# The second mixture's products in f32: fp16 halves of weights, rows and hidden values taken out

**Profile.** How to read it: one execution, slowest core, us unless ns; L and a number is a source line. 1 busy time by engine, 2 the same in 40 slices (tenths; PEclk the granted TensorE clock), 3 DMA queues, 4 the chain that set the end, 5 groups by cost and what they waited for, 6 DMA issues and landing times.

```text
span 562.2 us, 9142 instructions
## 1 busy us (share of the span) xinstructions
PE 394.8 (70%) x3252; PEld 266.2 (47%) x3252; DVE 354.0 (63%) x886; ACT 195.4 (35%) x397; POOL 236.9 (42%) x215
## 2 busy tenths in 40 slices
PE   1469899998957674139999999940047686686687
PEld 1346676776845453115555555520023452453455
DVE  5877967977686736483332332315869779769754
ACT  4015444545533442202222222220017236245252
POOL 5768765867492944167882211027224030000000
PEclk9979999999988876559999999995559688688799
DMA  7685646457260200512332121011101000000000
GB/s 233 193 263 165 231 150 196 164 169 259 91 194 2 94 19 1 178 37 85 114 110 70 39 57 48 21 47 56 37 1 38 0 20 1 1 20 1 1 20 20
DMA packets 39675, 48.40 MB, mean 86 GB/s; under 512 B 3056, under 2 KB 31600, under 8 KB 39632
## 3 DMA queue, kind: packets, MB, share of 16 engines
q1 hardware_dynamic: 37760, 42.70, 23.2%
q0 software_dynamic: 1872, 5.11, 3.3%
HBM read 34.31 MB, written 13.50 MB: 85 GB/s over the span
## 4 chain that ended last, share of the span: by engine, by line
PE 44%; DVE 37%; issue 7%; DMA 4%; ACT 3%; POOL 3%; SPq 1%; DVEq 0%; ACTq 0%; POOLq 0%
DVE nmx L894 5%; PE dve_b L1355 4%; DVE work L876 3%; DVE we L1275 3%; PE act_b L1593 3%; DVE we L1223 3%; PE act_b L1614 3%; PE act_b L1355 2%; PE act_b L1410 2%; PE act_b L1412 2%; PE act_b L1429 2%; PE act_b L1595 2%; PE act_b L1594 2%; PE dve_b L1384 2%; PE act_b L1616 2%
## 5 line engine op out<-in xcount | busy, mean ns | idle before, releaser
L1142 DVE TENSOR_TENSOR probs<-turn_b,probs 128x512 f16<-128x512 f32 x23 | 15.9, 691 | 81.1 <-ACT probs L759 81.1
L894 DVE TENSOR_REDUCE nmx<-dve_b 128x2 bf16<-128x512 f32 (+1 forms) x96 | 59.9, 678 | 5.6 <-PE dve_b L1385 5.4
L618 POOL TENSOR_TENSOR krstd<-kvar,const 128x2 f32<-128x2 f32 x8 | 5.7, 708 | 117.7 <-DVE kvar L1236 103.8
L673 ACT ACTIVATE probs<-act_b 128x512 f32<-128x512 f32 x96 | 50.8, 602 | 11.0 <-PE act_b L1414 10.8
L520 POOL TENSOR_TENSOR we<-stage,we 128x1024 f16<-128x1024 f32 x24 | 51.7, 2156 | 2.0
L1384 PE MATMUL dve_b<-region 128*128 128x128 f16 (+1 forms) x256 | 38.1, 258 | 15.9 <-DMA region<-stack_rows 12.0
L595 POOL DMA_INDIRECT vcols<-token_rows,index x23 | 23.3, 1015 | 55.6 <-PE turn_b L1580 38.8
L1412 PE MATMUL act_b<-nmR,pick 128*128 128x256 bf16 (+1 forms) x256 | 38.7, 255 | 0.0
L1410 PE MATMUL act_b<-region 128*128 128x256 f16 (+1 forms) x128 | 38.5, 342 | 0.3 <-ACT probs L673 0.3
L517 POOL TENSOR_SCALAR we<-stage 128x1024 f16<-128x1024 f32 x24 | 25.1, 1047 | 26.3 <-DMA stage<-in_weights 26.3
L518 POOL TENSOR_SCALAR stage<-stage 128x1024 f32<-128x1024 f32 (+2 forms) x36 | 35.2, 978 | 0.0
(11 more groups left out here) (234 smaller groups left out, 1137.9 us busy)
## 6 DMA issues: line engine op xcount, KB each, us to landing
stage<-in_weights SPq DMA_DIRECT2D x24, 512.0 KB, 5.1
stage<-in_weights SPq DMA_DIRECT2D x11, 384.0 KB, 3.7
stack_rows<-misc SPq DMA_DIRECT2D x8, 512.0 KB, 3.1
stack_rows<-misc SPq DMA_DIRECT2D x16, 256.0 KB, 3.4
region<-stack_rows SPq DMA_DIRECT2D x16, 256.0 KB, 2.8
region<-stack_rows SPq DMA_DIRECT2D x32, 128.0 KB, 3.2
expert_rows<-probs SPq DMA_DIRECT2D x23, 128.0 KB, 1.8
xres<-in_x SPq DMA_DIRECT2D x4, 256.0 KB, 6.5
```

The costliest lines, as they stand in the source:

```text
L673: act.activation(probs[:, k % 6, :], act_b(name)[:], ACT.Exp, scale=SCORE_DOWN).then_inc(act_used.sem, 1)
L894: dve.tensor_reduce(nmx[h][:, t, h0:h0 + nh], dve_b(name)[:].rearrange("p (h n) -> p h n", h=nh), X, ALU.max, negate=True).then_inc(dve_us ...
```

**Starting point.**

| what | value |
|---|---|
| time, median of 3 | 564.14 us (562.96 to 564.5) |
| profiled execution: time / span | 563.97 us / 562.2 us |
| mean granted TensorE clock | 0.866 of full |
| TensorE busy | 394.8 us (70%), 3252 matmuls |
| VectorE busy | 354.0 us (63%) |
| ScalarE busy | 195.4 us (35%) |
| GpSimd busy | 236.9 us (42%) |
| chain that ended last | TensorE 44%, VectorE 37%, issue 7%, DMA 4% |

**Reference program.**

```python
def _wkv(w, u, k, v):            # k = layernorm(x), v = ctx
    def step(carry, kv_t):
        p, q, o = carry
        kt, vt = kv_t
        no = jnp.maximum(o, u + kt)
        A = jnp.exp(o - no)
        E = jnp.exp(u + kt - no)
        y = (A * p + E * vt) / (A * q + E)
        ...
x = x + _wkv(...)

def _L1_ffn_ref(x, gate_w, w1, w2, w3, ws1, ws2, ws3):   # 8 experts and a shared one, 128 hidden
    xf = x.reshape(-1, dim)
    scores = jax.nn.sigmoid(xf @ gate_w.T)
    top_scores, sel_idx = jax.lax.top_k(scores, 2)
    routed = jnp.zeros_like(xf)
    for k in range(2):
        xs = xf * top_scores[:, k][:, None]
        h1 = jnp.einsum('td,ehd->teh', xs, w1)
        h3 = jnp.einsum('td,ehd->teh', xs, w3)
        h = jax.nn.silu(h1) * h3
        onehot = jax.nn.one_hot(sel_idx[:, k], 8)
        routed = routed + jnp.einsum('teh,te,edh->td', h, onehot, w2)
    shared = jax.nn.silu(xf @ ws1.T) * (xf @ ws3.T) @ ws2.T
    return (shared + routed).reshape(bs, slen, dim)
x = x + _L1_ffn_ref(layernorm(x), ...)
```

**Patch.** The second mixture's weights are loaded as f32 straight into `region`, without staging and splits, and its router weights into a small tile `w_gate`. Each of its three-matmul groups becomes one f32 matmul, the router's four become one. The turned rows and hidden values stay f32: one ScalarE copy from PSUM each, no low half on VectorE; their banks move from the `turn_b` ring to the `act_b` ring. The scale factors of the fp16 form (64 and 16) go.

```diff
-UNITS += [("b", 768 * k, 768) for k in range(9)]
+B_PARTS = 9
...
-            act += [f"mg{old}{t}{i}" for t in range(TT) for i in range(3)]
-            turn += [f"m{old}00", f"m{old}01"]
+            act += [f"{a}{old}{i}" for a, i in (("mg", "00"), ("mg", "01"), ("mg", "02"), ("mg", "10"), ("m", "00"), ("m", "01"), ("mg", "11"),
+                                                ("m", "02"), ("mg", "12"), ("m", "10"), ("m", "11"), ("m", "12"))]
...
-            turn.append(f"x4{new}")
+            act.append(f"x4{new}")
...
+        wb = region[:].bitcast(F32)
+        w_gate = sb("w_gate", [P, DC * EXPERTS])
...
-                if u < len(UNITS):
-                    load_unit(u)
-                    u += 1
+                if k < B_PARTS:
+                    n = B_COLS // B_PARTS
+                    sp.dma_start(wb[:, k * n:(k + 1) * n], w_d[:, B_FIRST + k * n:B_FIRST + (k + 1) * n]).then_inc(b_loaded, 16)
...
             for k in range(3, BLOCKS):
-                if E_UNITS + k - 3 < len(UNITS):
-                    split(E_UNITS + k - 3)
                 gather(k)
...
-                act.activation(backs[b].m16[:, t, 0, e0:e0 + n, :], turn_b(name)[:, 0:n * P].rearrange("p (e n) -> p e n", e=n), ACT.Copy)\
-                    .then_inc(back_highs.sem, 1)
+                act.activation(backs[b].m[:, t, e0:e0 + n, :], act_b(name)[:, 0:n * P].rearrange("p (e n) -> p e n", e=n), ACT.Copy)\
+                    .then_inc(act_used.sem, 1)
...
-            def turned_low(b):
-                dve.wait_ge(back_highs.sem, back_highs.at(f"x4{b}"))
-                dve.scalar_tensor_tensor(backs[b].x4T[:, 1], turn_b(f"x4{b}")[:].rearrange("p (c n) -> p c n", c=DC), A_UP, backs[b].x4T[:, 0],
-                                         ALU.mult, ALU.subtract).then_inc(turn_used.sem, 1)
...
-            def hidden_halves(b, t, c):
-                e0, n = CHUNKS1[c]
-                name = f"m{b}{t}{c}"
-                m16 = backs[b].m16
-                dve.wait_ge(back_highs.sem, back_highs.at(name))
-                dve.tensor_tensor(m16[:, t, 1, e0:e0 + n, :], turn_b(name)[:, 0:n * P].rearrange("p (e n) -> p e n", e=n),
-                                  m16[:, t, 0, e0:e0 + n, :], ALU.subtract).then_inc(turn_used.sem, 1)
...
+            def product(out, terms):
+                for i, (l, r) in enumerate(terms):
+                    ins = pe.matmul(out, l, r, start=(i == 0), stop=(i == len(terms) - 1))
+                return ins
...
-                    split_product(bank(name)[:, 0:n * P], [(rows_pair(backs[b].x4T, d, t), b_pair(off + d * NE1 * HID1 + e0 * P, n * P)) for d in range(DC)])\
-                        .then_inc(bank.filled.sem, 1)
+                    product(bank(name)[:, 0:n * P], [(backs[b].x4T[:, d, t * P:(t + 1) * P], wb[:, off + d * NE1 * HID1 + e0 * P:off + d * NE1 * HID1 + (e0 + n) * P])
+                                                     for d in range(DC)]).then_inc(bank.filled.sem, 1)
...
-                        pe.matmul(out, high_h, w_high, start=(e == 0), stop=False)
-                        pe.matmul(out, high_h, w_low, start=False, stop=False)
-                        ins = pe.matmul(out, low_h, w_high, start=False, stop=(e == NE1 - 1))
+                        ins = pe.matmul(out, backs[b].m[:, t, e, :], wb[:, W2 + e * DIM:W2 + (e + 1) * DIM], start=(e == 0), stop=(e == NE1 - 1))
```

More of the change, by code:

```diff
@@ L53 @@
 E_UNITS = len(UNITS)
-UNITS += [("b", 768 * k, 768) for k in range(9)]
-FIRST_COL = {"a": 0, "e": A_COLS, "b": A_COLS + E_COLS}
+B_PARTS = 9
+FIRST_COL = {"a": 0, "e": A_COLS}
+B_FIRST = A_COLS + E_COLS
 W_COLS = A_COLS + E_COLS + B_COLS
@@ L172, in ring_events @@
         if c:
-            turn += [f"m{old}{n}" for n in ("02", "10", "11", "12")]
             dve.append(f"mu{old}12")
         if new < BATCH:
-            turn.append(f"x4{new}")
+            act.append(f"x4{new}")
             dve.append(f"yT{new}1")
@@ L213, in kernel_body @@
         region = sb("region", [P, 2 * B_COLS], F16)
-        wb = [region[:, s * B_COLS:(s + 1) * B_COLS] for s in range(2)]
-        w_at = {"a": wa, "e": we, "b": wb}
+        wb = region[:].bitcast(F32)
+        w_gate = sb("w_gate", [P, DC * EXPERTS])
+        w_at = {"a": wa, "e": we}
         stage = [sb(f"stage{s}", [P, E0]) for s in range(STAGES)]
@@ L321, in __init__ @@
                 self.h1 = a[:, 2308:4612].rearrange("p (t n) -> p t n", t=TT)
-                self.m16 = a[:, 4612:6916].bitcast(F16).rearrange("p (t s e n) -> p t s e n", t=TT, s=2, e=NE1)
-                self.x4T = a[:, 6916:7428].bitcast(F16).rearrange("p (s c n) -> p s c n", s=2, c=DC)
+                self.m = a[:, 4612:6916].rearrange("p (t e n) -> p t e n", t=TT, e=NE1)
+                self.x4T = a[:, 6916:7428].rearrange("p (c n) -> p c n", c=DC)
                 self.x4n = a[:, 7428:7940].rearrange("p (t n) -> p t n", t=TT)
@@ L394, in kernel_body @@
         v_loaded = sem("v_loaded")
+        gate_loaded = sem("gate_loaded")
+        b_loaded = sem("b_loaded")
         y_gathered = [sem(f"y_gathered{b}") for b in batches]
@@ L401, in kernel_body @@
         wkv_exp = signal("wkv_exp", [f"{b}{c}" for b in batches for c in range(DC)])
-        back_highs = signal("back_highs", [n for c in range(BATCH + 1) for n in
-                                           [f"m{c - 1}{t}{i}" for t in range(TT) for i in range(3)] * (c > 0) + [f"x4{c}"] * (c < BATCH)])
         back_exp = signal("back_exp", batches)
@@ L456, in _ @@
                 load_x(b)
+            sp.dma_start(w_gate[:], w_d[:, A_GW:A_GW + DC * EXPERTS]).then_inc(gate_loaded, 16)
             unit = A_UNITS
@@ L481, in _ @@
             assert unit == split_by == E_UNITS
-            for u in range(E_UNITS, E_UNITS + STAGES):
-                load_unit(u)
             sp.wait_ge(turn_filled.sem, turn_filled.at(f"ot{INST - 1}1"))
@@ L488, in _ @@
                 sp.dma_start(vT[b][:], ctxT_d[b:b + 1].rearrange("o (c p) t -> p (o c) t", p=P)).then_inc(v_loaded, 16)
-            u = E_UNITS + STAGES
             for k in range(BLOCKS):
@@ L794, in back_gate @@
                 for e in range(e0, e0 + n):
-                    s = s12[:, t, e:e + 1] if e < EXPERTS else PROD_DOWN
+                    s = s12[:, t, e:e + 1] if e < EXPERTS else 1.0
                     r = slice((e - e0) * P, (e - e0 + 1) * P)
@@ L802, in back_hidden @@
                 name = f"m{b}{t}{c}"
-                act.wait_ge(turn_filled.sem, turn_filled.at(name))
-                act.activation(backs[b].m16[:, t, 0, e0:e0 + n, :], turn_b(name)[:, 0:n * P].rearrange("p (e n) -> p e n", e=n), ACT.Copy)\
-                    .then_inc(back_highs.sem, 1)
+                act.wait_ge(act_filled.sem, act_filled.at(name))
+                act.activation(backs[b].m[:, t, e0:e0 + n, :], act_b(name)[:, 0:n * P].rearrange("p (e n) -> p e n", e=n), ACT.Copy)\
+                    .then_inc(act_used.sem, 1)
             def back_turned(b):
-                act.wait_ge(turn_filled.sem, turn_filled.at(f"x4{b}"))
-                act.activation(backs[b].x4T[:, 0], turn_b(f"x4{b}")[:].rearrange("p (c n) -> p c n", c=DC), ACT.Copy, scale=A_UP).then_inc(back_highs.sem, 1)
+                act.wait_ge(act_filled.sem, act_filled.at(f"x4{b}"))
+                act.activation(backs[b].x4T, act_b(f"x4{b}")[:].rearrange("p (c n) -> p c n", c=DC), ACT.Copy).then_inc(act_used.sem, 1)
             for c in range(BATCH + 1):
@@ L1240, in last_rows @@
                 normed(backs[b].x4n, backs[b].x, 1).then_inc(back_rows.sem, 1)
-            def turned_low(b):
-                dve.wait_ge(back_highs.sem, back_highs.at(f"x4{b}"))
-                dve.scalar_tensor_tensor(backs[b].x4T[:, 1], turn_b(f"x4{b}")[:].rearrange("p (c n) -> p c n", c=DC), A_UP, backs[b].x4T[:, 0],
-                                         ALU.mult, ALU.subtract).then_inc(turn_used.sem, 1)
             def back_logits(b):
                 dve.wait_ge(dve_filled.sem, dve_filled.at(f"gl{b}"))
-                dve.tensor_scalar(klgx[:], dve_b(f"gl{b}")[:, 0:TT * EXPERTS].rearrange("p (t e) -> p t e", t=TT), PROD_DOWN, None,
-                                  ALU.mult).then_inc(dve_used.sem, 1)
+                dve.tensor_copy(klgx[:], dve_b(f"gl{b}")[:, 0:TT * EXPERTS].rearrange("p (t e) -> p t e", t=TT)).then_inc(dve_used.sem, 1)
             def back_scores(b):
@@ L1259, in back_scores @@
                     dve.wait_ge(act_used.sem, act_used.at(f"mg{b - 1}12"))
-                dve.tensor_scalar(s12[:], klg[:], PROD_DOWN, None, ALU.mult).then_inc(scores_ready.sem, 1)
+                dve.tensor_copy(s12[:], klg[:]).then_inc(scores_ready.sem, 1)
                 top2(klg)
@@ L1263, in back_scores @@
                 wait()
-                done(dve.scalar_tensor_tensor(sm[:], klg[:], H_UP * PROD_DOWN, hot[:, 0], ALU.mult, ALU.mult))
+                done(dve.tensor_tensor(sm[:], klg[:], hot[:, 0], ALU.mult))
                 wait()
@@ L1272, in back_up @@
                 for e in range(e0, e0 + n):
```

(63 more changed lines are left out.)

**Predicted.** It took the three overlapping passes as mostly bound by VectorE's chain and the last by TensorE. Last pass +5.7, three passes -3.9, turned low of pass 0 -0.7 summed to +1.1 us: 565.0 us, range 556 to 572.

**Outcome.** New time over old: 1.0156, so slower.

The changed kernel takes 573.0 us, the median of four runs (571.62 to 574.59), against 564.32 us for the kernel before beside it. The ratio is 1.0156, with a 95% interval of 1.0117 to 1.0196: slower by 1.6%, or 8.7 us, which is clear of the noise and under 2%. The profiled execution took 571.91 us, with a span of 570.1 us against 562.2.

The account below looks back on a forecast made before the run.

Parts of the forecast that it names:

- its net of -1.3 us for each of passes 1 to 3: Three passes overlapping scan and mixture: 2.7 us less VectorE work against 1.4 more down product, about -1.3 each, -3.9 in all.
- An f32 product costs four f16 passes: Gate or up product on TensorE: two f32 matmuls replace six f16 ones, 1.72 us against 1.29, a third more.
- The last pass grows by 5.7 us, less 0.7 for the low half of the turned rows: Last pass, TensorE's: a third more on about 17.3 us of products, +5.7; the turned low of pass 0 gives -0.7.
- GpSimd's splits bring nothing: Expert blocks: nine GpSimd splits leave, but TensorE is saturated there, so no gain.
- The low halves of hidden values are worth 2.0 us a pass on VectorE: VectorE's chain in each overlapping pass: two low halves at 516.57 (1.28 us) and one at 527.20 (0.69) go.
- The low half of the turned rows is worth 0.7 us more a pass, and nothing else changes before the first scan: VectorE's chain at 537.80: the turned low goes, 0.70 us a pass; no other term was summed for that stretch.
- The down product that holds the turnaround grows by 1.4 us a pass: Down product at 532.1 to 536.7: at its mixed clock 4.6 us becomes 5.5 to 6.5, +1.4.
- The slow side that the prediction named: TensorE idles longer, down product wholly at half clock, 7.7 us; each turnaround loses 1.7 us more than summed; time 570.

**Why the prediction was wrong: the longer products hold back the scan's keys.**

The change is slower by 8.7 us (573.0 against 564.3; ratio 1.0156) because an f32 product on TensorE costs a third more than the three f16 matmuls it replaces, and this outweighs the work that VectorE loses. With the products left in f16 and the rest of the change on VectorE and in the PSUM rings in place (low halves of rows and hidden values left out) the kernel took 559.1 us, ratio 0.9881: the f32 products cost 14 to 15.5 us, the rest of the change gave back 6. In the profiled executions the last pass grew by 5.5 us. In passes 1 to 3 the down products, which end each pass and hold up the next, added 5.0 us in all, the stretch before the pass's first scan added 2.1, and the removed VectorE work took off 5.5. The part ahead of the first pass added 0.85.

The prediction was 565.0 us, with 556 to 572. The step that failed is its net of -1.3 us for each of passes 1 to 3, -3.9 in all: they gave +1.6. Its steps:

- **An f32 product costs four f16 passes: right.** It was priced at 1.72 us; in the trace after, gate and up products start 1.72 us apart, where six f16 matmuls took 1.29. The Trainium skill, FP8 and Floating Point Precision, section TensorE Precision Notes, has true FP32 as four passes (high and low parts, all four products); the trace agrees.
- **The last pass grows by 5.7 us, less 0.7 for the low half of the turned rows, which VectorE no longer makes at a pass's end: right.** It went from 23.05 to 28.51 us at full clock, +5.5 where the sum has +5.0.
- **GpSimd's splits bring nothing: right.** The expert blocks keep their pace of 5.3 us each with 30 us less GpSimd work beside them.
- **The low halves of hidden values are worth 2.0 us a pass on VectorE: about right.** The pair of low halves gave 1.2 us (predicted 1.28) in each pass, the one after the second scan 0.5 to 0.8 (0.69).
- **The low half of the turned rows is worth 0.7 us more a pass, and nothing else changes before the first scan: wrong, and the largest miss.** The stretch runs from the turn of the normalised rows to the scan's first instruction. The prediction had it 2.1 us shorter over the three passes; it came out 2.1 us longer. The longer products in it were priced at nothing. TensorE works its queue in order, and the scan needs the turned keys, which stand behind four gate and up products: 6.9 us where they were 5.2, and a router of eight 8-column f32 records that takes 1.03 us where sixteen f16 ones took 0.56. VectorE waited 1.44, 0.59 and 1.69 us for the keys. With that turn moved ahead of the second pair the stretch fell from 12.35, 9.64 and 9.65 us to 11.38, 8.98 and 7.89, and the kernel to 567.1 us, ratio 1.0031. With f16 products and the keys in their old place it took 9.27, 8.98 and 7.90 us. So in passes 2 and 3 the wait for the keys is the whole effect of the f32 products there. The 2.1 us that are left in pass 1 come with half clock, I take it: there the router takes 1.70 us to the next start and the first gate product 3.17, where they take 0.89 and 1.80 in the last pass. That start is partly chance: in the kernel with the extra matmuls, which all stand behind it, it took 13.57 us instead of 12.35.
- **The down product that holds the turnaround grows by 1.4 us a pass: nearly right in size, with a cause left out.** It grew by 1.4, 1.9 and 1.8 us, 0.8 more than summed. The prediction scaled the product, four thirds, at its old mixed clock, and the clock before was indeed mixed: 0.50 at the product's start in passes 1 and 2. What it left out is that freeing VectorE and the turned values' ring also moved TensorE's waits: it now idles 5.38 us in one piece before the product instead of 2.70, 2.80 and 3.41, and the granted clock is 0.50 when the product starts in all three passes. With 44 extra matmuls in that wait the clock stayed at 1.00, the product took 3.9 us and the whole kernel 564.95 us, ratio 1.0: 8 to 9 us less for more work. The same trick in the kernel before gave only 1.3 us (563.4 against 564.7, ratio 0.9982 with an interval that touches 1): its passes 1 to 3 gained 2.5 us, since there VectorE's statistics and normalised rows set the turnaround at 3.3 us right behind, and its last pass lost 1.7 to half clock. The slow side that the prediction named, half clock in the whole of this product (7.7 us), is thus a mechanism that was at work, in a part of its length: the product took 5.6 to 6.3 us. The Trainium skill, TensorE: Matmul & The Clock Gate, section HAM oscillation, warns of idle gaps between bursts that throttle the array each time; the trace agrees, at a gap of 5.4 us.

The 5.5 us between -3.9 and +1.6 are 4.2 from the stretch before the first scan, 0.8 from the down product, and 0.5 from smaller VectorE gains. Of what is left of the miss, 0.5 us lie in the last pass, and 0.85 us ahead of the first turn, where TensorE's clock rose 1 to 2 us later at the start of the expert blocks. With a change that does not touch that part it rose as late as 257 us, against 252 and 254, and the part took 418.4 us against 415.2, so I take the 0.85 us for chance.

Moving the turned values between PSUM rings was not neutral either. With f32 products but the turned values in their old ring, the one from which VectorE reads the keys, the kernel took 568.2 us, ratio 1.0048, against 1.0156. That ring holds TensorE 3.36 us early, so the idle time is cut in two, the clock dips under a product that nobody waits for, and the last down product runs at full clock in two of three passes. With both the extra matmuls and the earlier keys' turn the changed kernel took 560.6 us, ratio 0.9925 (0.9899 to 0.9951), faster than the kernel before, with or without extra matmuls of its own (0.9982), in spite of the longer last pass. So the longer last pass is the price of f32 as such; the loss in passes 1 to 3 lay in where the third more work and TensorE's idle time stood, and could be won back. How the ring's and the keys' medians fell by 5 and 6 us, when their profiled passes show 3 to 4, stays open; both can act on the clock's dips, which differ between executions.

**What to carry to other kernels.**

Price a matmul that stands behind a wait at the clock which that wait leaves, and when a change frees another engine, ask where the idle time of TensorE moves to: one long gap ahead of the product that others wait for is worse than two short ones. When products in an in-order queue get longer, look for the short instruction behind them that another engine needs, and move it ahead. And three f16 matmuls against one f32 is a trade of a third more TensorE time against whatever the halves cost elsewhere: here it cost 14 to 15.5 us and gave back 6.

**What the runs showed of the hardware.**

- Forty-four matmuls without a purpose, 4.7 us of them in each of three waits, made a kernel 8 to 9 us faster (from a ratio of 1.0156 to 1.0), by holding the granted clock at 1.00.
- An f32 matmul of 256 columns took 0.22 us per record at full clock, two records each (18 in 3.9 us), four times an f16 one (44 in 4.7 us), while a 128-column f32 turn took 0.11 us, half of what an f32 matmul of that width takes (four records in 0.45 us, two matmuls). Turns in f32 do not price f32 matmuls.
- With 8 columns the f32 form no longer costs a third more but twice as much: 1.03 us for eight records against 0.56 for sixteen f16 matmuls that also held all four cross terms.
- The same kernel's runs spread by up to 6 us (566.0 to 572.1 with the keys' turn moved); in the profiled executions the clock at the start of the expert blocks rose anywhere from 252 to 257 us, and what lies ahead of the first pass took 414.0 to 418.4 us.
